# Turning, multiplying and copying out the softmax weights sooner in three attention stages

## The edit

PE turns the weights one slot after their exponential rather than two, and multiplies two slots after rather than three. ACT takes the exponential of its slot first, then copies the turned weights of one slot back, and copies the finished products of the last batch in slot 1 rather than slot 3.

```diff
@@ PE, attention(ph).step
-                        b2, g2, k2 = slot(b, g, 2)
+                        b2, g2, k2 = slot(b, g, 1)
                         if has(k2):
                             turn_weights(b2, g2)
...
-                        b3, g3, k3 = slot(b, g, 3)
+                        b3, g3, k3 = slot(b, g, 2)
                         if has(k3):
                             products(b3, p if k3 == 0 else 1 - p, g3)
@@ ACT, attention(ph).step
                     for g in range(NG):
-                        if g == 3 and has(-1):
-                            copy_products(b - 1)
-                        b2, g2, k2 = slot(b, g, 2)
+                        if has(0):
+                            weights(b, g)
+                        b2, g2, k2 = slot(b, g, 1)
                         if has(k2):
                             copy_weights(b2, g2)
-                        if has(0):
-                            weights(b, g)
+                        if g == 1 and has(-1):
+                            copy_products(b - 1)
                         if g == 3 and has(2):
                             copy_queries(ph, b + 2, p)
```

## The computation

```python
scores = jnp.einsum('bhqd,bhkd->bhqk', q, k) / jnp.sqrt(jnp.float32(DEPTH))
attn = jax.nn.softmax(scores, axis=-1)
ctx = jnp.einsum('bhqk,bhkd->bhqd', attn, v)
ctx = ctx.transpose(0, 2, 1, 3).reshape(q.shape[0], q.shape[1], D_MODEL)
return ctx @ proj_w.T + proj_b          # layer 0 has no projections
```

## Where the time went without the edit

| what | before |
|---|---|
| time, median of 3 runs | 837.61 us (837.39 to 839.02) |
| the profiled execution: its own time, span | 833.11 us, 831.4 us |
| PE busy | 642.3 us (77% of the span) |
| DVE busy | 591.6 us (71%) |
| ACT busy | 546.7 us (66%) |
| POOL busy | 342.5 us (41%) |
| chain that ended last | DVE 42%, PE 39%, ACT 9%, issue 5%, POOL 4% |

### Its profile

How to read it: one execution, slowest core, us unless ns; L and a number is a source line. 1 busy time by engine, 2 the same in 40 slices (tenths; PEclk the granted TensorE clock), 3 DMA queues, 4 the chain that set the end, 5 groups by cost and what they waited for, 6 DMA issues and landing times.

```text
span 831.4 us, 16256 instructions
## 1 busy us (share of the span) xinstructions
PE 642.3 (77%) x5189; PEld 536.7 (65%) x5192; DVE 591.6 (71%) x2593; ACT 546.7 (66%) x1229; POOL 342.5 (41%) x414
## 2 busy tenths in 40 slices
PE   6768855679969777777777643564998899999998
PEld 6545543457659766666666532363987566999998
DVE  7866899457961899999999999577315677333342
ACT  6565647588855677887887722141446977878775
POOL 5643134446623576776776764353003341000000
PEclk9788955569999999999999955585999899999999
DMA  4233500000031000000000120000042000000000
GB/s 127 30 45 63 170 1 0 0 1 2 1 68 36 1 2 1 2 1 2 1 2 1 39 54 10 1 1 1 1 116 87 2 2 1 6 5 4 8 4 7
DMA packets 34322, 18.87 MB, mean 23 GB/s; under 512 B 12038, under 2 KB 30526, under 8 KB 34238
## 3 DMA queue, kind: packets, MB, share of 16 engines
q1 hardware_dynamic: 34237, 17.84, 9.1%
HBM read 13.63 MB, written 0.52 MB: 17 GB/s over the span
## 4 chain that ended last, share of the span: by engine, by line
DVE 42%; PE 39%; ACT 9%; issue 5%; POOL 4%; DVEq 0%; ACTq 0%; POOLq 0%
DVE sb_shared L2102 16%; DVE sb_v L2093 12%; PE bank L1176 7%; PE bank L1184 7%; PE bank L880 3%; PE bank L891 2%; PE bank L800 2%; ACT sb_k_st L1388 2%; PE bank L1261 2%; PE bank L777 2%; PE bank L751 2%; PE bank L1005 1%; POOL sb_q_st L573 1%; ACT sb_p_sb L1468 1%; DVE sb_shared L2254 1%
## 5 line engine op out<-in xcount | busy, mean ns | idle before, releaser
L2102 DVE MATCH_REPLACE8 sb_shared<-sb_v,sb_shared 128x128 f32<-128x128 f32 x512 | 137.5, 294 | 0.0
L2093 DVE MAX8 sb_v<-sb_shared 128x8 f32<-128x128 f32 x512 | 112.3, 292 | 2.9 <-ACT sb_shared L1557 0.2
L545 POOL TENSOR_TENSOR sb_rstd<-sb_ve,sb_minus_half 128x1 f32<-128x1 f32 x48 | 26.7, 558 | 202.8 <-DVE sb_ve L1790 196.7
L1034 PE MATMUL bank<-sb_w,sb_hT 128*128 128x128 f32 x512 | 70.4, 281 | 30.2 <-ACT sb_id_rep L1566 30.1
L1650 ACT ACTIVATE sb_k_part<-bank,sb_b_col 128x128 f32<-128x128 f32 x256 | 70.8, 389 | 26.5 <-PE bank L1176 26.3
L1034 PEld LDWEIGHTS bank<-sb_w,sb_hT 128*128 128x128 f32 x512 | 63.6, 194 | 34.6 <-ACT sb_hT L1535 34.2
L1957 DVE TENSOR_REDUCE sb_mx<-bank 128x4 f32<-128x512 f32 x96 | 65.6, 683 | 25.2 <-PE bank L800 24.9
L2198 DVE SCALAR_TENSOR_TENSOR sb_x_res<-bank,sb_gates,sb_x_res 128x128 f32<-128x128 f32 x64 | 22.5, 351 | 71.8 <-PE bank L1184 71.8
L1474 ACT COPY sb_pt_sb<-bank 128x512 f32<-128x512 f32 x96 | 57.1, 594 | 23.7 <-PE bank L880 21.7
L1005 PE MATMUL bank<-sb_ctx_tok,sb_w 128*128 128x128 f32 x512 | 71.2, 284 | 1.7 <-DVE sb_x_res L2002 1.7
L1965 DVE TENSOR_TENSOR sb_p_sb<-bank,sb_mx 128x512 f32<-128x512 f32 x96 | 66.0, 687 | 5.0
(11 more groups left out here) (312 smaller groups left out, 1579.0 us busy)
## 6 DMA issues: line engine op xcount, KB each, us to landing
sb_w<-in_L_ffn_w SPq DMA_DIRECT2D x16, 256.0 KB, 5.8
sb_w<-in_L_ffn_W SPq DMA_DIRECT2D x16, 256.0 KB, 4.9
sb_k_st<-sb_k_part SPq DMA_DIRECT2D x48, 64.0 KB
sb_w<-in_L_ffn_W_down SPq DMA_DIRECT2D x2, 456.0 KB
sb_w<-in_L_ffn_W_up SPq DMA_DIRECT2D x1, 682.0 KB
sb_ctx_tok<-in_ctx SPq DMA_DIRECT2D x1, 512.0 KB, 4.2
sb_x_res<-in_x SPq DMA_DIRECT2D x1, 512.0 KB, 5.5
sb_k_st<-sb_k_part SPq DMA_DIRECT2D x16, 32.0 KB
```

Source lines behind the costliest of these rows:

```text
L1034: ins = pe.matmul(Y_BANK[1][:, 0:D], hT[:, e % 2, c, :], w2[:, e, c, :], start=(c == 0), stop=(c == NC - 1))
L2093: found[j] = own.mark(dve.max(v8[:, r, j, rnd, :], src[:, r, j, :]))
L2102: taken[j] = own.mark(dve.match_replace(sel[:, r, j, :], v8[:, r, j, rnd, :], src[:, r, j, :], TAKEN))
```

## On the chip

The kernel now needs 1.5% more time.

| | before | after |
|---|---|---|
| time, median of 4 runs | 837.5 us (836.04 to 839.02) | 850.38 us (847.38 to 851.87) |
| ratio, 95% interval | | 1.0149 (1.0115 to 1.0183) |
| the profiled execution: its own time, span | 833.11 us, 831.4 us | 851.03 us, 849.3 us |
| first to last exponential of `attn0` | 70.1 us | 76.0 us |
| the same of `attn1` | 66.5 us | 71.1 us |

The kernel became 12.9 us slower. The two profiled spans differ by 17.9 us, because the profiled execution of before was quicker than all four runs in the table; the three attentions, whose rows are worked out of the starts of L1468 in the timeline, account for 16.2 us of that by themselves.

The account below looks back on a forecast made before the run. No engine alone bounds attention: a loop through the queries sets attn3's period, while PE fills attn1. Gains of 1.5 (attn3), 1 (attn0) and 3 (drains) less 2 (attn1) give 3.5 us, from 837.6 to 834.1 us; range 829.5 to 839 us.

Parts of the forecast that it names:

- the price of the closer turn: In slot 3, PE turns weights whose exponential starts only after the turned input is copied, waiting about 0.4 us.
- The loop through the queries: In attn3, query copy, split, scale, normalising, turn and input copy set the period; taking the product copy out saves about 0.45 us a batch.
- A batch of `attn3`, "still about 7.5 us": From 7.72 us to about 7.5 us after the new PE wait; some 0.2 us over seven batches, 1.5 us gained.
- `attn1`, a loss of 2 us: PE already busy 9.82 of 10 us; new 0.4 us wait less 0.2 us saved, counted as 2 us lost over eight batches.
- `attn0`, a gain of 1 us "by the same loop": Same query loop as attn3, but its middle waits for a key transfer, so about 1 us gained.
- The drains, a gain of 3 us: End of each attention: one slot less of PE and ACT alternation, about 1 us less each, 3 us in all.
- The way to a slower end, 844 us: PE waits 0.3 us in 24 batches for exponentials and copies, no drain gain: about 844 us; chance of slower 0.21.

## Looking back

### Why the prediction was wrong

The forecast was 834.1 us, 3.5 us faster; measured were 850.38 us, 12.9 us slower. The main cause: with the turn of the weights one slot behind their exponential, the matrix engine (PE) waits for exponentials that stand in ScalarE's list behind the copy of the turned input, itself a wait for PE, and behind the work that follows that copy in the same slot. PE's waits for exponentials rose from 0.7 to 24.1 us, 14.5 us of it at the turns of the group whose exponential stands behind that copy. With the input copy moved behind the exponential, and nothing else, the changed kernel took 835.76 us beside 835.61 us of the kernel before; the same move in the kernel before was worth 0.3% only.

The step that failed is the price of the closer turn: the forecast set it at one wait of about 0.4 us a batch, more than made up in two attentions by an earlier copy of the products and a shorter end. It put at nothing a second wait in each steady batch, the first batches of each attention, and the last two.

- **The loop through the queries.** The forecast said that the product copy lies in a loop from query copy to query copy and that taking it out is worth about 0.45 us a batch. That step was right for the kernel before: with this copy alone moved, a batch of `attn3` fell from 7.72 to 7.31 us and the kernel to 830.92 from 835.61 us. In the full change the two waits of PE in such a batch (0.28 us for the normalised input, 0.36 us for shifted scores) did go, but two others of 0.34 and 0.48 us came.
- **A batch of `attn3`, "still about 7.5 us".** This step failed. The new wait for the exponential was foreseen at 0.4 us and was 0.48 us. Left out was a second one, 0.34 us for the moved product copy, which the products need one slot sooner. PE was already busy for 7.08 us of the 7.72, and the two waits add to that: 7.90 us. With 0.82 us of waits in place of 0.64, there is no room for a gain. Still, the four middle batches make up only 0.79 us of the 5.77 us that `attn3` grew; most of it lies in its first and last two.
- **`attn1`, a loss of 2 us.** The direction was right, the size not: a steady batch grew by 0.62 us (8.21 to 8.83), not by the forecast's 0.4 less 0.2 us (which over eight batches make 1.6 us, and not 2). PE now waits 0.59 us for the exponential and 0.25 us for the turn of the input, where it waited about 0.17 us in all. The exponential begins 1.36 us after its input is ready, since the copy of keys stands ahead of the input copy; before it was 0.95 us late too, and with a slot more of lead PE did not wait for it.
- **`attn0`, a gain of 1 us "by the same loop".** This failed like `attn3`, and more: the batches behind the key transfer took 8.36 and 8.17 us instead of 6.97 and 7.24. PE waits 0.65 us for the exponential and 0.39 us for the product copy in each. The wait for the key transfer itself was 11.0 us instead of 8.2, and the batch that holds it makes up 3.33 of the 5.86 us that `attn0` grew; in all profiles the batch behind that transfer begins between 70.9 and 75.1 us, whenever the batches before it ended. Why the transfer of this run ended later was not tried.
- **The first batches.** The forecast did not look at them. In the first batches of `attn1` and `attn3` ScalarE places keys right behind the input copy, and three waits of PE for the exponential behind them were 2.90, 2.04 and 2.48 us. The first two batches of `attn3` took 22.7 instead of 19.8 us; with the input copy moved, 18.5 us. Part of this may be the clock: the second of them had a granted clock of 0.72 instead of 0.83 and PE busy for 8.51 instead of 7.81 us, and no run separates that from the wait.
- **The drains, a gain of 3 us.** This failed. What comes behind the last exponential did get shorter, by 0.3 us in `attn0`, 0.9 in `attn1` and 0.6 in `attn3`, counted to matmuls of the next stage. But the last two batches, on which the forecast put nothing, became 1.0, 1.1 and 2.1 us longer, so the ends lost some 2.4 us.
- **The way to a slower end, 844 us.** The forecast named it: PE with less lead waits in every batch. It took the wait as 0.3 us in 24 batches, an average that no row showed (7.2 us, so 844.8 us by its own numbers), and gave slower 21%. The direction of this case came true, and its size was too small.

The Trainium skill, page "PSUM — Partial Sum Buffer", section "Engine vs sequencer instructions", states that ScalarE's queue is strictly first in, first out, and that matmuls start and complete in program order. The trace agrees: in `attn1` an exponential whose input was ready at 208.06 us began at 209.42, right behind the input copy that began at 209.25, and the turn, the query projection and all later matmuls of PE came behind it.

### What to carry to other kernels

A slot of lead between two in-order engines can hide what else stands in their lists: here an exponential that was 0.95 us late cost nothing as long as its reader came a slot later. Before taking the lead away, follow the one item that now has no slack (here each group's exponential) through the other engine's list and add up what is ahead of it in every kind of batch, the first ones too. Where an engine is busy for 92% of a period, as PE was here, list all of its waits, also those that a moved copy brings with it: here they made up the whole rest of the period. Parts of a change can have opposite signs: here one of its moves alone made the kernel 0.55% faster, and the whole made it 1.5% slower.

### What the runs showed of the hardware

One kernel's time tends to be longer in runs with a lower mean granted clock: among 19 runs of the kernel before on one chip, the fastest, 832.91 us, had 0.887 and the slowest, 839.73 us, had 0.872, though 835.46 us had 0.889. That spread of 0.8% is more than the gain of the product copy, so a single profile says little on sums over the whole kernel, while the length of a steady batch, at a granted clock of 1.00, can be compared to about a tenth of a microsecond: such batches of `attn3` took 7.71 to 7.82 us before, 7.90 to 7.91 us after, and 7.22 to 7.35 us with the product copy alone moved. In the first batches the granted clock is lower and not the same from profile to profile (0.83 and 0.83 in `attn3` before, 0.84 and 0.72 after), so their lengths hold both the waits and the clock.
